# Row dot products of a graph attention layer on VectorE instead of TensorE, with written-out orders for the first and last graphs

## What was changed

VectorE forms the two dot products of each row from Wh in PSUM, before the low part of Wh is taken, with a sum over the row (row_dots). The step S, its matmuls and the vectors that it needed go. The transposed output activations (ot) get a second buffer; mixing writes into x1 itself. The order of all engines is written out for the first graphs and for the last, with a body of other lags between: in pass i TensorE has WH of graph i, AT of i-1, Q, K, V and scores of i-2, PV of i-3 and WO of i-4.

```diff
-PJ_ORDER = (("PV0", 5), ("PV1", 5), ("ZT", 2), ("WH0", 2), ("V0", 4), ("WH1", 2), ("V1", 4), ("Q0", 3), ("K0", 3),
-            ("AT0", 2), ("WO0", 5), ("WO1", 5), ("AT1", 2), ("Q1", 3), ("K1", 3), ("OB", 3), ("S", 1))
...
+PJ_ORDER = (("K0", 2), ("WO0", 4), ("WO1", 4), ("AT0", 1), ("AT1", 1), ("Q1", 2), ("WH0", 0), ("WH1", 0), ("K1", 2),
+    ("PV0", 3), ("ZT", 0), ("PV1", 3), ("V0", 2), ("V1", 2), ("Q0", 1))
...
-            def attention_terms(g):
...
             def spread_terms(g):
 
-                need_evicted(pe, "S", g)
+                pe.wait_ge(s_done, 4 * (g + 1))
...
+            def first_graphs():
+                project_wh(0, 0); project_wh(0, 1); spread_terms(0); project_wh(1, 0); project_wh(1, 1)
+                mix_rows(0, 0); mix_rows(0, 1); spread_terms(1); mix_rows(1, 0); mix_rows(1, 1)
+                project_qk(0, "q", 0); project_qk(0, "k", 0); project_qk(0, "q", 1); scores(0, 0)
...
             def body(i):
...
+                project_qk(i - 2, "k", 0)
+                project_o(i - 4, 0)
+                scores(i - 2, 0)
+                project_o(i - 4, 1)
+                mix_rows(i - 1, 0)
+                mix_rows(i - 1, 1)
+                project_qk(i - 2, "q", 1)
+                project_wh(i, 0)
+                project_wh(i, 1)
+                project_qk(i - 2, "k", 1)
+                probs_times_v(i - 3, 0)
+                spread_terms(i)
+                probs_times_v(i - 3, 1)
+                scores(i - 2, 1)
+                project_v(i - 2, 0)
+                project_v(i - 2, 1)
+                project_qk(i - 1, "q", 0)
...
+                project_v(B - 1, 0); project_v(B - 1, 1); project_o(B - 3, 0); project_o(B - 3, 1)
+                project_o(B - 2, 0); project_o(B - 2, 1); probs_times_v(B - 1, 0); probs_times_v(B - 1, 1)
+                project_o(B - 1, 0); project_o(B - 1, 1)
...
-            def s_sums(g):
-                need_product(dve, "S", g)
-                need_product(dve, "ZT", g - 1)
-                need(dve, z_leaky_done, g)
-                dve.tensor_reduce(s_terms[:], pj[:, bank("S", g), 0:4 * RT].rearrange("p (r part s) -> p r s part", part=2, s=2),
-                                  AX_X, ALU.add).then_inc(pj_free[bank("S", g)], 1)
+            def row_dots(g, r):
+
+                dve.wait_ge(wh_hi_done, 2 * g + r + 1)
+                if g == 0:
+                    dve.wait_ge(a_loaded, 16)
+                if r == 0:
+                    need(dve, z_leaky_done, g)
+                    need(dve, z_exp_done, g)
+                for s in range(2):
+                    need(dve, s_done, 4 * g + 2 * r + s - 1)
+                    dve.scalar_tensor_tensor(out=dot_terms[:, s, :], in0=pj[:, bank(f"WH{r}", g), :], scalar=1.0,
+                                             in1=a_rows[:, s, :], op0=ALU.mult, op1=ALU.mult,
+                                             accum_out=s_terms[:, r, s:s + 1]).then_inc(s_done, 1)
...
-            def attention_vectors():
...
-            def wa_remainder():
...
```

More of the change, by code:

```diff
@@ L21 @@
 BANKS = 4
-PJ_ORDER = (("PV0", 5), ("PV1", 5), ("ZT", 2), ("WH0", 2), ("V0", 4), ("WH1", 2), ("V1", 4), ("Q0", 3), ("K0", 3),
-            ("AT0", 2), ("WO0", 5), ("WO1", 5), ("AT1", 2), ("Q1", 3), ("K1", 3), ("OB", 3), ("S", 1))
-PASSES_BEHIND = 6
-def pj_uses(graphs):
[L32 to L37, removed]
+PJ_FIRST = (("WH0", 0), ("WH1", 0), ("ZT", 0), ("WH0", 1), ("WH1", 1), ("AT0", 0), ("AT1", 0), ("ZT", 1), ("AT0", 1),
[5 rows of a table added]
+PJ_ORDER = (("K0", 2), ("WO0", 4), ("WO1", 4), ("AT0", 1), ("AT1", 1), ("Q1", 2), ("WH0", 0), ("WH1", 0), ("K1", 2),
+    ("PV0", 3), ("ZT", 0), ("PV1", 3), ("V0", 2), ("V1", 2), ("Q0", 1))
+PJ_LAST = (("K0", 5), ("WO0", 7), ("AT0", 4), ("WO1", 7), ("AT1", 4), ("Q1", 5), ("WH0", 3), ("K1", 5), ("WH1", 3),
[7 rows of a table added]
+def pj_uses(graphs):
+    order = list(PJ_FIRST)
+    for i in range(5, graphs - 3):
+        order += [(step, i - lag) for step, lag in PJ_ORDER]
+    order += [(step, graphs - back) for step, back in PJ_LAST]
+    return {use: n for n, use in enumerate(order)}
 def need(eng, sem, value):
@@ L132, in build @@
         o_parts = sb("o_parts", [P, 2, RT * D], F16)
-        ot = sb("ot", [P, 2, RT, KC, P], F16)
+        ot = [sb(f"ot{i}", [P, 2, RT, KC, P], F16) for i in range(2)]
         y_out = sb("y_out", [P, RT, D], F32)
@@ L174, in build @@
         wh_hi_done = sem("wh_hi_done")
+        s_done = sem("s_done")
         maskt_landed = sem("maskt_landed")
@@ L194, in build @@
         o_lo_done = sem("o_lo_done")
-        ot_landed = sem("ot_landed")
+        ot_landed = [sem(f"ot_landed{i}") for i in range(2)]
         y_done = sem("y_done")
@@ L318, in _ @@
-            for i in range(B + PASSES_BEHIND):
+                sp.dma_start(bo_rows, bo.rearrange("(one d) -> one d", one=1).to_broadcast([P, D])).then_inc(bias_loaded, 16)
+            def first_graphs():
+                load_x(0); load_adj(0); load_x(1); load_weight("gat"); load_biases(); load_adj(1); load_weight("q")
+                transpose_h0(0); load_weight("k"); load_attention(); load_weight("v"); transpose_mask(0)
+                load_adj(2); transpose_h0(1); transpose_mask(1); load_weight("o"); load_x(2); transpose_h1(0)
+                transpose_h0(2); load_x(3); load_adj(3); transpose_mask(2); transpose_h1(1); transpose_p(0, 0)
+                transpose_h0(3); transpose_p(0, 1); transpose_p(0, 2); transpose_mask(3); transpose_p(0, 3)
+                load_x(4); transpose_h1(2); load_adj(4); transpose_p(1, 0); transpose_o(0); transpose_p(1, 1)
+                transpose_p(1, 2); transpose_h0(4); transpose_p(1, 3); store_y(0); transpose_mask(4); load_x(5)
+                load_adj(5); transpose_h1(3); transpose_p(2, 0); transpose_o(1); transpose_p(2, 1)
+                transpose_p(2, 2); transpose_h0(5); transpose_p(2, 3); transpose_mask(5); load_x(6); load_adj(6)
+                transpose_h1(4); transpose_p(3, 0); store_y(1); transpose_o(2); transpose_p(3, 1); transpose_p(3, 2)
+                transpose_h0(6); transpose_p(3, 3); transpose_mask(6); load_x(7); load_adj(7); transpose_h1(5)
+                store_y(2); transpose_p(4, 0); transpose_o(3); transpose_p(4, 1); transpose_p(4, 2)
@@ new lines, in body, with last_graphs @@
+            def body(i):
+                transpose_h0(i)
+                transpose_p(i - 3, 3)
+                transpose_mask(i)
+                load_x(i + 1)
+                load_adj(i + 1)
+                store_y(i - 4)
+                transpose_h1(i - 1)
+                transpose_p(i - 2, 0)
+                transpose_o(i - 3)
+                transpose_p(i - 2, 1)
+                transpose_p(i - 2, 2)
+            def last_graphs():
+                transpose_h0(B - 5); transpose_p(B - 8, 3); load_x(B - 4); transpose_mask(B - 5); store_y(B - 9)
+                transpose_h1(B - 6); load_adj(B - 4); transpose_p(B - 7, 0); transpose_o(B - 8)
+                transpose_p(B - 7, 1); transpose_p(B - 7, 2); transpose_h0(B - 4); transpose_p(B - 7, 3)
+                load_adj(B - 3); load_x(B - 3); transpose_mask(B - 4); store_y(B - 8); transpose_h1(B - 5)
+                transpose_p(B - 6, 0); transpose_o(B - 7); load_adj(B - 2); transpose_p(B - 6, 1)
+                transpose_p(B - 6, 2); transpose_h0(B - 3); transpose_mask(B - 3); transpose_p(B - 6, 3)
+                store_y(B - 7); load_x(B - 2); transpose_h1(B - 4); transpose_p(B - 5, 0); transpose_o(B - 6)
+                transpose_p(B - 5, 1); transpose_p(B - 5, 2); load_adj(B - 1); transpose_p(B - 5, 3)
+                transpose_h0(B - 2); load_x(B - 1); transpose_h1(B - 3); store_y(B - 6); transpose_mask(B - 2)
+                transpose_o(B - 5); transpose_p(B - 4, 0); transpose_p(B - 4, 1); transpose_h0(B - 1)
+                store_y(B - 5); transpose_p(B - 4, 2); transpose_p(B - 4, 3); transpose_mask(B - 1)
+                transpose_h1(B - 2); transpose_o(B - 4); transpose_p(B - 3, 0); transpose_p(B - 3, 1)
+                transpose_p(B - 3, 2); transpose_p(B - 3, 3); store_y(B - 4); transpose_h1(B - 1)
+                transpose_p(B - 2, 0); transpose_p(B - 2, 1); transpose_p(B - 2, 2); transpose_p(B - 2, 3)
+                transpose_o(B - 3); transpose_p(B - 1, 0); transpose_p(B - 1, 1); transpose_o(B - 2)
+                transpose_p(B - 1, 2); transpose_p(B - 1, 3); store_y(B - 3); transpose_o(B - 1); store_y(B - 2)
+                store_y(B - 1)
@@ L319, in _ @@
+            first_graphs()
+            for i in range(7, B - 5):
                 body(i)
+            last_graphs()
             sp.wait_ge(y_stored, 16 * B)
@@ new lines, in body @@
+            def body(i):
+                h_head(0, i)
+                h_remainder(0, i)
+                p_remainder(i - 3, 3)
+                residual(i - 1, 0)
+                residual(i - 1, 1)
+                norm_factors(1, i - 1)
+                p_remainder(i - 2, 0)
+                mask_of(i)
+                h_head(1, i - 1)
```

(198 more changed lines are left out.)

396 lines of the change are left out of this document (143 added, 253 removed), and 12 rows, old and new, of tables (PJ_FIRST, PJ_LAST).

## The program it belongs to

```python
# layer 0, per graph
h = relu(layernorm(x))
Wh = h @ W                                  # 256 x 512
s_i = Wh @ a1; s_j = Wh @ a2                # two dot products per row
e = leaky(s_i[:, None] + s_j[None, :])
e = where(adj > 0, e, -9e15)
x = x + leaky(softmax(e, axis=1) @ Wh)
# layer 1, per graph: 8 heads of 64
h = relu(layernorm(x))
q, k, v = h @ Wq + bq, h @ Wk + bk, h @ Wv + bv
o = softmax(where(adj > 0, q k^T / 8, -1e9)) @ v
x = x + relu(o @ Wo + bo)
```

## Baseline

| | before |
|---|---|
| median time | 2329.18 us |
| profiled execution: time, span | 2329.82 us, 2328.0 us |
| mean granted TensorE clock | 0.993 |
| PE busy | 2260.9 us (97%) |
| DVE (VectorE) busy | 1290.7 us (55%) |
| ACT (ScalarE) busy | 1568.6 us (67%) |
| POOL (GpSimd) busy | 1646.5 us (71%) |
| share of PE in the chain that ended last | 93% |

### One profiled run, no edit

One profiled execution on the slowest core, in us unless ns is written; L12 is line 12 of the kernel. 1 busy time (PEld: TensorE's weight loads), 2 busy tenths in 40 slices (PEclk: granted clock), 3 DMA queues, 4 the chain that ended last, 5 costly groups with the idle time before them and its releaser, 6 DMA issues.

```text
span 2328.0 us, 60540 instructions
## 1 busy us (share of the span) xinstructions
PE 2260.9 (97%) x21900; PEld 1481.6 (64%) x21900; DVE 1290.7 (55%) x5147; ACT 1568.6 (67%) x4040; POOL 1646.5 (71%) x1225
## 2 busy tenths in 40 slices
PE   2999999999999999999999999999999999999996
PEld 1666666666666666666666666666666666666664
DVE  4555655555556556556556456456556555555553
ACT  3767667667667677676676676676676676676662
POOL 4677777676776776776776776776777777777762
PEclk8999999999999999999999999999999999999998
DMA  5576786776667677677677767767767767767654
GB/s 167 113 152 137 153 152 137 150 151 144 146 148 149 140 155 145 139 153 148 141 151 153 141 147 152 146 145 150 149 137 154 153 136 154 154 136 149 147 112 107
DMA packets 1023688, 337.14 MB, mean 145 GB/s; under 512 B 971424, under 2 KB 987808, under 8 KB 1023392
## 3 DMA queue, kind: packets, MB, share of 16 engines
q1 hardware_dynamic: 1023392, 333.27, 69.0%
HBM read 56.37 MB, written 33.55 MB: 39 GB/s over the span
## 4 chain that ended last, share of the span: by engine, by line
PE 93%; POOL 2%; issue 1%; DVE 1%; DMA 1%; ACT 1%; SPq 0%; POOLq 0%; DVEq 0%; ACTq 0%
PE pj L427 28%; PE pj L428 28%; PE pj L429 28%; PE lg L513 8%; PE pj L468 1%; DMA x_in<-in_x_dram 1%; DMA ot<-o_parts 1%; PE pj L456 1%; POOL p_parts L365 1%; PE pj L458 0%; POOL o_parts L376 0%; POOL x L360 0%; DVE y_out L874 0%; POOL o_parts L372 0%; DVE stats L765 0%
## 5 line engine op out<-in xcount | busy, mean ns | idle before, releaser
L660 ACT ACTIVATE p_exp<-scores_neg,negmax 128x256 f32<-128x256 f32 x1024 | 507.8, 498 | 268.4 <-DVE negmax L829 265.1
L365 POOL TENSOR_TENSOR p_parts<-p_exp,p_parts 128x1024 f16<-128x1024 f32 x256 | 546.5, 2135 | 21.7 <-ACT p_parts L669 21.6
L360 POOL TENSOR_TENSOR x<-mixed,x_in 128x512 f32<-128x512 f32 x128 | 160.1, 1272 | 360.1 <-DVE y_out L858 347.5
L829 DVE CUSTOM_DVE_ANT_0 scores_neg<-lg,mask 128x256 f32<-128x256 f32 x1024 | 387.2, 420 | 0.4 <-issue 0.3
L756 DVE TENSOR_TENSOR wh_lo<-pj,wh_hi 128x512 f16<-128x512 f32 x128 | 87.8, 686 | 388.8 <-ACT wh_hi L602 388.8
L345 POOL TENSOR_TENSOR h_parts<-hn,h_parts 128x1024 f16<-128x1024 f32 x128 | 272.8, 2131 | 10.3
L427 PE MATMUL pj<-h1t,w_hi_q 128*128 128x256 f16 x1024 | 279.2, 273 | 0.9 <-DMA h1t<-h_parts 0.8
L429 PE MATMUL pj<-h1t,w_lo_q 128*128 128x256 f16 x1024 | 279.1, 273 | 0.0
L428 PE MATMUL pj<-h1t,w_hi_q 128*128 128x256 f16 x1024 | 279.1, 273 | 0.0
L427 PE MATMUL pj<-h1t,w_hi_k 128*128 128x256 f16 x1024 | 279.1, 273 | 0.0
L429 PE MATMUL pj<-h1t,w_lo_k 128*128 128x256 f16 x1024 | 279.1, 273 | 0.0
(11 more groups left out here) (115 smaller groups left out, 6283.3 us busy)
## 6 DMA issues: line engine op xcount, KB each, us to landing
x_in<-in_x_dram SPq DMA_DIRECT2D x64, 512.0 KB, 4.2
out_dram<-y_out SPq DMA_DIRECT2D x64, 512.0 KB, 5.1
adj_in<-in_adj_dram SPq DMA_DIRECT2D x64, 256.0 KB, 3.3
pt<-p_parts SPq DMA_TRANSPOSE x256, 3.9
p_exp<-in_L_gnn_W_dram SPq DMA_DIRECT2D x1, 1024.0 KB, 7.5
scores_neg<-in_L_gnn_Wq_dram SPq DMA_DIRECT2D x1, 1024.0 KB, 10.4
maskt<-mask SPq DMA_TRANSPOSE x64, 2.5
h0t<-h_parts SPq DMA_TRANSPOSE x64, 4.4
```

Source lines behind the costliest of these rows:

```text
L360: pool.tensor_tensor(x1[g % 3][:, r, :], mixed[:, r, :], x_in[g % 2][:, r, :], ALU.add).then_inc(x1_done, 1)
L365: pool.tensor_tensor(p_parts[k % 2][:, 1, :], p_exp[:, k % 2, :, :].rearrange("p j n -> p (j n)"), p_parts[k % 2][:, 0, :], ALU.subtract). ...
L660: last = act.activation(p_exp[:, k % 2, s, :], scores_neg[:, k % 2, s, :], ACT.Exp, bias=negmax[:, k % 2, s:s + 1], scale=-1.0, accum_out= ...
L829: last = dve.tensor_tensor_reduce(out=scores_neg[:, k % 2, s, :], in0=lg[:, k % 2, j, r * N:(r + 1) * N], in1=mask[g % 4][:, r, :], scale= ...
```

## A guess before measuring

The prediction took TensorE to bound the kernel (busy 2260.9 of 2328.0 us). Narrow matmuls, start and end were taken off: 2329 - 27 - 12 - 5 = 2285 us, range 2268 to 2303.

## Measured

Change in run time: +0.53%.

The changed kernel takes 2340.91 us (median of six runs, 2337.83 to 2344.77) against 2328.74 us before: a ratio of 1.0053, interval 1.0041 to 1.0065. I had forecast 2285 us.

What follows compares the result with a forecast made beforehand.

Steps and rivals of the forecast that it cites:

- The step that failed: Steady passes: K1 and PV0 stand between WH1 and the transposed terms, so TensorE was expected to have no steady wait.
- the narrow matmuls taken off TensorE: Row dot products: 16 matmuls of two to four columns go, 0.42 us a graph, 27 us over sixty-four graphs.
- the start: First graphs: 21.1 us wait for attention vectors and 5.0 us of products go, s_terms waits shrink; 12 us counted.
- the end: Before the output projections: the 11.6 us wait is partly filled by projections of earlier graphs; 5 us counted.
- about 2.9 us a graph: VectorE's added work: four 128x512 products with a sum, net of the small sum; busy some 23.5 of 36 us, off the path.
- The two rows that I named: Profile rows behind VectorE's cost: 678 ns for a product with accumulation, 692 ns for a source in PSUM.
- The other side: Dots delay bank release or score terms; TensorE waits 1 us in each of 58 steady passes, 2343 us; slower had chance 0.06.

## Looking back

### Why the prediction was wrong

**The cause.** In the changed kernel GpSimd makes the mask late in the pass, SyncE's queue stands at the mask's transpose (487.8 us in all, 14.5 us before), and the load of x, the load of adj and the store of y, 1.28 MB, come out together right ahead of the transpose into h1t, the transposed input of layer 1. That transpose then takes 7.9 us from issue to landing instead of 4.3 us, and TensorE, which has no other work in its order, waits for it about 1 us in 33 of some 53 passes between 200 and 2100 us: 34.3 us, and 10.1 us more for ot, the transposed attention output, whose transpose stands behind it in the queue. With the mask made earlier in GpSimd's pass, and nothing else changed, the kernel took 2285.7 us; with the mask early but the three transfers held back to their place right ahead of the transpose it took 2376.7 us. With x left ahead of the transpose and only the load of adj and the store of y put behind it, VectorE still waited 44.0 us for x, but no wait for h1t was left, so late x is not what makes that wait; the kernel took 2326.3 us, with 42.6 us of waits for ot (19.5 us in the changed kernel).

That the transfers stretch the transpose is shown; how they do it is not. The Trainium skill, "DMA: Bandwidth & Descriptors", section "Queues, rings and completion order", says that SyncE has one row of rings, and each DMA engine consumes descriptors in ring order. The trace agrees as far as it goes: 7.9 against 4.3 us, by what was issued just ahead. No run here tells that order from transfers that merely share the DMA engines.

**The step that failed** was the sentence that the new order puts two products between Wh and the transposed score terms, "so I expect no steady wait". I looked for a steady wait only where the dot products could cause one. That place was fine: TensorE waited 2.0 us for score terms in all, and with the dot products cut to 32 of 512 columns the time was 2340.75 us, the same. I did not read SyncE's new order. In the old one adj stood behind the mask's transpose, x and y behind the transpose into h0t, and a transpose of probabilities came between them and h1t; in the new one all three stand between the mask's transpose and that into h1t. The order alone is not at fault, since the kernel with the early mask has the same one: it is the order together with the queue's wait for the mask. From 200 to 2100 us TensorE idled 3.0 us before and 44.5 us after: 41.5 us.

**The terms of the sum.** For the narrow matmuls taken off TensorE I had counted 27 us: right in size. In the kernel with the early mask TensorE is busy 2233.4 us against 2260.9 us, 27.5 us less. In the changed kernel only 14.7 us show, since each wait also leaves the tail of the matmul ahead of it as busy time, as here (TensorE, changed kernel: start, us, instruction, idle before):

```profile
1038.27 0.38 PE L478 MATMUL pj<-w_hi_v,h1t 128*128 128x512 f16 x1
1039.57 0.28 PE L476 MATMUL pj<-h1t,w_hi_q 128*128 128x256 f16 x1 [0.92 <-DMA h1t<-h_parts]
```

The starts are 1.30 us apart instead of the 0.22 us of back-to-back matmuls of that shape, 1.08 us lost where 0.92 us count as idle. The 51 waits for h1t and ot at 0.16 us make some 8 of the missing 13 us (an estimate from this one wait); the rest is in part the clock, told at the end. Whether the 27 us can be had depends on the order: with 14 of 16 of these matmuls left out of the kernel before, only 9 us of 24 came back.

For the start, where the wait for the attention vectors goes, I had counted 12 us: it gave 8.2 us of idle time in the first 150 us (44.2 to 36.1). The 12 us were too high by half; the first product now waits 17.4 us for the transposed input h0t and the first mixing 14.9 us for the low part of its attention weights. For the end, where other projections fill the wait for ot, I had counted 5 us: right, 19.1 to 14.0 us of idle time in the last 91 us, of which the waits for ot gave 2.7 us (11.6 to 8.9).

For VectorE I had counted about 2.9 us a graph. The two rows that I named give 2.6 us (four times 0.69 us less 0.16 us); the read of each sum, 83 ns, which I left unsaid, makes up most of the rest. Measured are 2.8 us (166.7 us of products and 21.4 us of reads, less 9.9 us, over 64 graphs). VectorE's busy time rose by 3.8 us a graph all the same; the rest lies mainly in one step that the prediction does not name (see the last section). It did not set the time.

That the kernel with the early mask, at 2285.7 us, hits the forecast is in part luck. In its first 150 us it gave back 7.1 us of idle time and not 12, and between these and the last 91 us another 3.7 us that the sum did not hold.

**The sum of what happened**, from TensorE's busy and idle time: -14.7 busy, +41.5 idle in the steady passes, -8.2 at the start, -5.0 at the end, -0.3 elsewhere, which is +13.3 of the 13.4 us by which the span grew.

**The other side** had been put at 1 us of waiting in each of 58 steady passes and 2343 us (TensorE's body has 56 passes). The size was about right and the time was nearly that; its cause, late bank release or late score terms, was not, so the nearness is luck. I gave it too little chance because I checked only that one cause.

### What to carry to other kernels

When a change rewrites the order of several engines, read the order of the DMA queue as carefully as that of the engine that bounds the kernel: ask which issue the queue stands at, what is let go behind it, and which transpose on the path comes next. A mask can be the operation to move although no engine waits for it, because the queue waits for it in order. And moving a transfer is not free either: with all three behind the transpose VectorE waited 303.4 us for x, and with adj and y behind it TensorE waited 42.6 us for ot; of the places tried here, only the gap 8 us ahead cost nothing (0.1 us idle in 1900).

### What the runs showed of the hardware

A transpose issued right behind 1.28 MB of loads and stores held SyncE's queue 5.8 us for its issue alone in the pass shown (median 5.0 us), where it held it 2.0 us with the transfers 8 us ahead (median 1.9 us).

VectorE's last step of the output, which adds x1 and reads two operands from SBUF, took 1.26 us on average after the change and 0.67 us before. In this pass of the changed kernel it fell beside a subtraction of two operands on GpSimd (VectorE, GpSimd, and VectorE 31 us earlier, without one):

```profile
1048.33 2.14 DVE L953 SCALAR_TENSOR_TENSOR y_out<-y_out,x 128x512 f32<-128x512 f32 x1
```

```profile
1047.80 2.13 POOL L364 TENSOR_TENSOR h_parts<-hn,h_parts 128x1024 f16<-128x1024 f32 x1
```

```profile
1017.10 0.69 DVE L953 SCALAR_TENSOR_TENSOR y_out<-y_out,x 128x512 f32<-128x512 f32 x1
```

The subtraction ended at 1049.93 us and the step 0.54 us later.

TensorE's clock can make a wait dearer than it looks. In the kernel whose transpose was put ahead of the three transfers, TensorE idled 3.40 us for ot in a pass, and the matmuls behind that wait ran at the lower level, 1.2 GHz (granted clock 0.50 from 1056.8 to 1061.0 us), at 0.61 us instead of 0.38 us:

```profile
1056.84 0.61 PE L476 MATMUL pj<-w_hi_o,ot 128*128 128x512 f16 x1 [3.40 <-DMA ot<-o_parts]
```

Its mean granted clock was 0.962 (0.993 with the early mask), and its busy time rose to 2316.6 us against 2233.4 us for the same matmuls: 83 us on top of the idle time. The clock makes most of that: by the mean clocks over the two spans (2540.8 and 2284.3 us) it is some 80 us, an estimate. The 1 us waits of the changed kernel left its mean clock at 0.992; behind two of its longer waits for h1t, 2.4 and 2.1 us, the granted clock was at 0.5 for 3.4 us each (from 1684.4 and 2080.4 us), which added some 3 us to its busy time.
